# The end plane of the second tile of a group made by ScalarE in a Mamba and table-lookup FFN kernel

## The chip, the cores and the metric

The kernel runs on the 8 cores of one Trainium2 chip, the same program on each. The metric is device time in microseconds of the slowest core. Each core has TensorE (PE), VectorE (DVE), ScalarE (ACT), GpSimd (POOL) and SyncE (SP), which issues most DMAs.

## The reference

Inputs are x (4 x 512 x 512) and a context (4 x 512 x 256). Two blocks follow each other:

```
x = x + mamba(ctx, gate = layernorm(x))     # 512 channels, 16 states, causal convolution of width 4
x = x + ffn(layernorm(x))

ffn:  w = lut[idx]                          # lut: 16 fp32 numbers; idx: int32, 0 to 15
      h = silu(x @ w_gate.T) * (x @ w_up.T) # 1376 x 512 each
      y = h @ w_down.T                      # 512 x 1376
mamba: state = state * exp(delta * A) + delta * u * B;  y = sum over states of state * C
```

The weights of the FFN thus exist only as indices into a table of 16 numbers and are decoded on the chip. Each core computes 256 of the 2048 tokens.

## The kernel before, in words

Setup (to about 43 us of the trace): projection, convolution and the scan's coefficients. Then the scan loop runs over the DS = 16 states n. For each state ScalarE makes four decays (`decay`, line 417), POOL the product of du and the row of B (`state`, line 326), VectorE four scans over 512 columns (`scans`, line 722), TensorE turns the result (`turn`, line 966), and ScalarE weighs it (`weigh`, line 435).

Into this loop the decoding of the weights is woven. It works in tiles s of up to 1024 columns: 22 for gate and up (the last two have 768), then 5 for the down projection. The partitions hold each index twice: the lower 64 for the table's values 0 to 7, the upper 64 for 8 to 15.

- SP loads a tile of int32 indices to `idx_in` (two buffers, line 238).
- `cast(s)` on ScalarE (line 408) writes them as int16 to `idx_s`, with the per-partition bias `below`: 0 on the lower half, -8 on the upper.
- `planes(g, first, last)` on VectorE (lines 628 to 638) handles the tiles of a group at once: eight instructions, for q = 0 to 7, each comparing `idx_s` with the constant q and writing 1 or 0 to `plane[:, q]` in fp16. It waits for the last cast of the group (`idx_cast`), and for each plane until TensorE has done with it (`plane_free`).
- `decode(s)` on TensorE (lines 867 to 885) multiplies, per unit of 512 columns, the eight planes by the eight slices of `table` and sums them in one PSUM bank. `table` (line 623) holds, per partition, the value of the partition's table half for each q, split in two fp16 parts.
- `copy_unit` on ScalarE (line 392, and 396 and 397 for the down tiles) stores the unit as fp16 weights.

Which tiles form a group is fixed by hand: `TILES = (2,) * 10 + (1,) * 5 + (0,)`. After the scans of state n VectorE makes the planes of group n + 1, so groups 1 to 10 have two tiles (planes of 2048 columns; group 10, of 768-column tiles, 1536) and groups 11 to 15 one tile of 1024. Tiles 0 and 1 (group 0) are decoded one by one in the setup. A two-tile group has four units. The order on ScalarE in a step n is written out (lines 489 to 518): the last decay of the state, the copy of unit 1 of group n, `cast` of the second tile of group n + 1, the copies of units 2 and 3, three decays of the next state, two weighings, `cast` of the first tile of group n + 2, the copy of unit 0 of group n + 1. A step of a two-tile group therefore has this order around the change:

```
if (s, k) != (own[0], 0):
    copy_unit(s, k)
if (s, k) == (own[0], 1) and TILES[n] == 2:
    cast(SCAN_STEPS[n] + 1)
```

Behind the scans come the gate, the norm, and the FFN's matmuls (lines 1009 and 1019), beside which six further down tiles are decoded by another method (lines 527 and 770).

In the setup VectorE scales the table (line 605, the fifth `lut_step`), splits the half that a partition needs (lines 616 to 620) and spreads it to `table` (line 623). POOL then halves some biases and weights (lines 292 to 300).

Of the kernel before, what the change touches and what calls it, by code (L numbers as in the profile page):

```python
# [18 lines left out]
ALU = mybir.AluOpType  # L19
# [7 lines left out]
P = 128  # L27
# [5 lines left out]
def mamba_ffn(nc, ctx_t, x_gate, x_own, win_t, conv_w, conv_b, xproj_t, dt_t, dt_b, a_log, d_skip, lut_rep, shape_c,  # L33
# [48 lines left out]
    with ctx:  # L82
# [3 lines left out]
        def sb(name, shape, dt=F32, stack=ctx):  # L86
            return stack.enter_context(nc.sbuf_tensor(name, shape, dt))
# [22 lines left out]
        lut_s = sb("lut_s", [P, NLUT // 2 + NLUT])  # L110
        lut_half, lut_all = lut_s[:, 0:NLUT // 2], lut_s[:, NLUT // 2:]
        lut_d = sb("lut_d", [P, NPAIR])
        lut_hi16 = sb("lut_hi16", [P, NPAIR], F16)
# [47 lines left out]
        with ExitStack() as decoding:  # L161
            plane = sb("plane", [P, PLANES, 2 * KG * P], F16, stack=decoding)
            idx_in = sb("idx_in", [P, 2, KG * P], I32, stack=decoding)
            idx_s = sb("idx_s", [P, 2, 2 * KG * P], I16, stack=decoding)
        xn = sb("xn", [P, TT, KG, 2, HALF])
        xt_hi = sb("xt_hi", [P, KG, TO], F16)
# [9 lines left out]
            x_loaded  # L176
            idxd_loaded half_ready halves_ready proj_half pad_zero setup_act diag_ready skip_diag lut_step table_ready xp_ready xpad_ready v_ready
            vh_ready u_ready xdbl_ready xdbl_copied dt_ready abs_ready relu_ready exp_ready w_ready t_ready ln_ready
# [36 lines left out]
        def offset(s):  # L215
            g = group(s)
            return sum(width(t) for t in range(SCAN_STEPS[g - 1] if g else 0, s))

        def planes_through(g):
# [67 lines left out]
        def _(pool):  # L287
            pool.memset(half[:], -0.5).then_inc(S["half_ready"], 1)
            for et in range(ET):
                pool.memset(xpad[:, et, 0:KC - 1], 0.0).then_inc(S["pad_zero"], 1)  # L290
            pool.wait_ge(S["cb_loaded"], 16)
            pool.tensor_scalar(cb_half, vec[:, 0, :], 0.5, 1.0, ALU.mult, ALU.mult).then_inc(S["halves_ready"], 1)
# [82 lines left out]
        def _(act):  # L375
# [207 lines left out]
        def _(dve):  # L583
# [36 lines left out]
            dve.tensor_tensor(lut_parts[:, :, 1], lut_half, lut_parts[:, :, 0], ALU.subtract).then_inc(step, 1)  # L620

# [244 lines left out]
        def _(pe):  # L866
            def decode(s):
                g, c0 = group(s), offset(s)
                for i, (c, w) in enumerate(units(s)):
                    k = unit_no(s) + i  # L870
                    last = s + 1 == SCAN_STEPS[g] and i + 1 == len(units(s))
                    if k >= 3:
                        pe.wait_ge(S["unit_copied"], k - 2)
                    for q in range(PLANES):
                        if i == 0 and g and s == SCAN_STEPS[g - 1]:
                            pe.wait_ge(S["planes_ready"], planes_through(g - 1) + q + 1)
                        if i == 0 and g == 0:
                            pe.wait_ge(S["planes_ready"], s * PLANES + q + 1)
                        if s == 0 and i == 0:
                            pe.wait_ge(S["table_ready"], 1)  # L880
                        m = pe.matmul(bank[DEC_BANK[k % 3]][:, 0:w], table[:, q, :], plane[:, q, c0 + c:c0 + c + w],  # L881
                                      start=(q == 0), stop=(q == PLANES - 1))
                        if last and q + 1 < PLANES:
                            m.then_inc(S["plane_free"], 1)
                    m.then_inc(S["unit_ready"], 1)
# [238 lines left out]
```

## Time and profile before

| what | value |
|---|---|
| median of 3 timed runs | 249.51 us (249.29 to 251.81) |
| the profiled execution's own time | 249.27 us |
| span of its slowest core (core 4) | 247.5 us (cores: 245.7 to 247.5) |
| busy on core 4: TensorE, VectorE, ScalarE, POOL | 217.3, 228.1, 189.0, 105.3 us |

A row of the profile names the engine, the line of the kernel, the operation, out<-in with shapes and types, and xcount. A timeline row gives start and length in us, of several like instructions together where xcount is above 1; the bracket at its end is the idle time of the engine before it and whose result ended that. In a row of groups the busy time comes first, then the mean of one instruction in ns, then the idle time before. Neighbouring instructions of one engine overlap a little, so that a run of x8 is shorter than eight times one. The granted clock of TensorE is 1.00 at 2.4 GHz and 0.50 at 1.2 GHz.

### The profile page before, as it was taken

Reading aid. Unit: us, or ns where it says so; the run is one execution under the profiler, and the core shown is the slowest. Engines: PE = TensorE matmul, PEld = TensorE weight load, DVE = VectorE, ACT = ScalarE, POOL = GpSimd, SP = SyncE. Lnnn points to the kernel's source line nnn. Section 1 sums busy time; section 2 is a strip of 40 time slices with the busy share of each in tenths; the row PEclk is TensorE's granted clock in tenths of the full one; section 3 lists DMA queues with packets and bytes.
Section 4 is the critical chain, followed back from the end, with each engine's and each line's share of the span. In section 5 each row is a group of like instructions: output and inputs, shape, how many; then the busy total and the mean of one; then the engine's idle time right before and its main releaser. Section 6 shows DMA issues by size and latency. Waiting matters only on the chain.

```text
span 247.5 us, 3272 instructions; the slowest of 8 cores (245.7 to 247.5 us)
## 1 busy us (share of the span) xinstructions
PE 217.3 (88%) x1120; PEld 117.9 (48%) x1120; DVE 228.1 (92%) x359; ACT 189.0 (76%) x302; POOL 105.3 (43%) x62
## 2 busy tenths in 40 slices
PE   7999997399989899899899997777919999999995
PEld 2442343224544344344343543333316888888874
DVE  0699899997999999999999999999998999999962
ACT  2157999964997987988977999999875778879330
POOL 0002650726429458458458577787630011101110
PEclk9999679858999999999999999999785999999999
DMA  5585476253764996995985996975600000000002
GB/s 109 116 259 162 68 213 111 85 160 73 191 171 124 145 280 149 203 250 139 217 205 110 192 226 117 183 142 90 164 1 0 4 0 3 0 0 3 0 4 85
DMA packets 13121, 29.41 MB, mean 119 GB/s; under 512 B 4368, under 2 KB 4752, under 8 KB 13104
## 3 DMA queue, kind: packets, MB, share of 16 engines
q1 hardware_dynamic: 8160, 21.40, 34.0%
q0 software_dynamic: 2016, 7.60, 16.4%
q10 hardware_dynamic: 2928, 0.19, 1.1%
q8 instruction: 9, 0.15, 0.3%
q14 instruction: 8, 0.07, 0.1%
HBM read 22.60 MB, written 0.56 MB: 94 GB/s over the span
## 4 chain that ended last, share of the span: by engine, by line
PE 42%; DVE 37%; ACT 5%; issue 5%; DVEq 0%
DVE plane L637 21%; PE bank L881 18%; PE bank L1009 16%; DVE h L722 10%; PE bank L1019 6%; PE bank L980 1%; ACT idx_s L408 1%; PE bank L986 1%; DVE h L715 1%; DVE du L697 1%; ACT bank L417 1%; DVE delta L686 1%; DVE acc_d L817 1%; DVE delta L692 1%; ACT w_gu L392 1%
## 5 line engine op out<-in xcount | busy, mean ns | idle before, releaser
L881 PE MATMUL bank<-plane,table 128*128 128x512 f16 (+1 forms) x432 | 110.7, 394 | 7.6 <-DVE plane L637 6.5
L326 POOL TENSOR_TENSOR h<-du,b_rows 128x2048 f32<-128x2048 f32 x15 | 67.8, 4523 | 57.2 <-DVE plane L637 47.9
L881 PEld LDWEIGHTS bank<-plane,table 128*128 128x128 f16 x432 | 42.0, 100 | 70.1 <-DVE plane L637 30.3
L722 DVE TENSOR_TENSOR_SCAN h<-bank,h 128x512 f32<-128x512 f32 x64 | 72.9, 1197 | 0.0
L637 DVE TENSOR_SCALAR plane<-idx_s 128x2048 f16<-128x2048 int16 (+2 forms) x136 | 69.4, 575 | 1.8 <-PE bank L881 1.5
L417 ACT ACTIVATE bank<-delta,neg_a 128x512 f32<-128x512 f32 x64 | 41.9, 690 | 0.2 <-DVE h L722 0.2
L392 ACT CAST w_gu<-bank 128x512 f16<-128x512 f32 (+1 forms) x44 | 25.1, 578 | 17.1 <-PE bank L881 16.4
L1009 PE MATMUL bank<-xt_hi,w_gu 128*128 128x256 f16 (+1 forms) x176 | 37.3, 273 | 0.1
L1009 PE MATMUL bank<-xt_lo,w_gu 128*128 128x256 f16 (+1 forms) x176 | 37.2, 272 | 0.0
L966 PE MATMUL bank<-consts,h 128*128 128x128 f32 x128 | 21.0, 287 | 12.5 <-DVE h L722 8.7
L527 ACT ACTIVATE pair<-bit,lut_s,lut_d 128x512 f32<-128x512 int16 x42 | 30.7, 805 | 1.2 <-DVE bit L740 1.2
L408 ACT ACTIVATE idx_s<-idx_in,consts 128x1024 int16<-128x1024 int32 (+1 forms) x27 | 30.7, 1136 | 0.0
L770 DVE COPY_PREDICATED pair<-bits,pair 128x2048 f32<-128x2048 int16 (+2 forms) x18 | 28.4, 1576 | 0.0
L367 POOL TENSOR_TENSOR wd<-pair,wd 128x512 f16<-128x512 f32 x6 | 7.0, 1160 | 41.4 <-ACT wd L535 41.4
L966 PEld LDWEIGHTS bank<-consts,h 128*128 128x128 f32 x128 | 15.2, 143 | 19.5 <-DVE h L722 12.8
L1009 PEld LDWEIGHTS bank<-xt_lo,w_gu 128*128 128x128 f16 (+1 forms) x176 | 17.6, 100 | 1.8
L1009 PEld LDWEIGHTS bank<-xt_hi,w_gu 128*128 128x128 f16 (+1 forms) x176 | 17.3, 100 | 2.4 <-issue 0.3
L435 ACT ACTIVATE y_part<-bank,ct 128x512 f32<-128x512 f32 x28 | 17.6, 680 | 0.1
L1019 PE MATMUL bank<-wd,h_hi 128*128 128x256 f16 (+3 forms) x66 | 14.9, 308 | 0.0
L1019 PE MATMUL bank<-wd,h_lo 128*128 128x256 f16 (+3 forms) x33 | 10.2, 308 | 0.0
L439 ACT COPY xpad<-bank 128x512 f32<-128x512 f32 x4 | 2.3, 586 | 10.2 <-PE bank L891 10.2
L535 ACT CAST wd<-pair 128x512 f16<-128x512 f32 x6 | 3.7, 618 | 7.7 <-DVE pair L770 7.7
(110 smaller groups left out, 213.2 us busy)
## 6 DMA issues: line engine op xcount, KB each, us to landing
idx_in<-in_idx_gu SPq DMA_DIRECT2D x20, 512.0 KB, 5.1
b_rows<-b_scratch SPq DMA_DIRECT2D x8, 512.0 KB, 7.6
acc_d<-y_part POOLq DMA_DIRECT2D x7, 512.0 KB, 9.9
z_t<-y_part POOLq DMA_DIRECT2D x6, 512.0 KB, 7.0
idx_in<-in_idx_dn SPq DMA_DIRECT2D x10, 256.0 KB, 4.8
xg_sb<-in_x_gate SPq DMA_DIRECT2D x1, 1024.0 KB, 10.4
idx_d<-in_idx_dn POOLq DMA_DIRECT2D x1, 768.0 KB, 10.5
idx_in<-in_idx_gu SPq DMA_DIRECT2D x2, 384.0 KB, 4.3
```

The lines of the kernel that those rows point to most:

```text
L326: pool.tensor_tensor(h[:, n % HSLOTS], du[:], b_rows[:, g % 2, n % GRP:n % GRP + 1, :].to_broadcast([P, ET, L]), ALU.mult).then_inc(S["db_ ...
L392: act.copy(w_gu[:, gu_col(s) + c:gu_col(s) + c + w], bank[DEC_BANK[k % 3]][:, 0:w])\
L408: act.activation(idx_s[:, g % 2, c:c + w], idx_in[:, s % 2, 0:w], ACT.Identity, bias=below)\
L417: act.activation(decay_bank(n, et)[:], delta[:, et, :], ACT.Exp, scale=neg_a[:, et, n:n + 1]).then_inc(S["dec_done"], 1)
L527: act.activation(pair[:, j % 2, k, :], bit0[:, j % 2, :], ACT.Identity, scale=lut_d[:, k:k + 1], bias=lut_all[:, 2 * k:2 * k + 1]).then_in ...
L637: dve.tensor_scalar(plane[:, q, c:c + w], idx_s[:, g % 2, c:c + w], float(q), None, ALU.is_equal).then_inc(S["planes_ready"], 1)
L722: dve.tensor_tensor_scan(h[:, n % HSLOTS, et, :], decay_bank(n, et)[:], h[:, n % HSLOTS, et, :], 0.0, ALU.mult, ALU.add).then_inc(S["scan_ ...
L770: dve.copy_predicated(dst[:, :, 0, 0, :], bits[:, i:i + 1, :].to_broadcast([P, k, HID]), dst[:, :, 1, 0, :]).then_inc(S["level"] if i == 2 ...
L881: m = pe.matmul(bank[DEC_BANK[k % 3]][:, 0:w], table[:, q, :], plane[:, q, c0 + c:c0 + c + w], start=(q == 0), stop=(q == PLANES - 1))
L966: m = pe.transpose(bank[TURN_BANK[tt]][:, et * P:(et + 1) * P], h[:, n % HSLOTS, et, OWN + tt * P:OWN + (tt + 1) * P], ident)
L1009: m = pe.matmul(bank[GU_BANK[j % 4]][0:r, part * TO:(part + 1) * TO], w_gu[:, c0 + g * r:c0 + (g + 1) * r], v[:, g, :], start=(k == 0), st ...
L1019: m = pe.matmul(bank[b][:, 0:c1 - c0], v[0:r, j, toks], w[0:r, j, c0:c1], start=(j == 0 and i == 0), stop=(j == JT - 1 and i == 2))
```

## The change

For the second tile of each two-tile group ScalarE makes one of the eight planes itself, from the int32 indices: relu(scale * idx + bias), which is 1 for one index value and 0 for the fifteen others. On the lower half (scale -1, bias 1) that is index 0, on the upper half (scale 1, bias -14) index 15. So that both belong to the same q = 0, the upper half's table is turned by one row: q = 0 stands for 15 there and q = 1 to 7 for 8 to 14, the cast's bias is -7 in place of -8, and VectorE's own plane q = 0 compares with a value per partition (0 or 8). That plane is made last (`PLANE_ORDER`), on the planes of a two-tile group over the first tile only. ScalarE's activation stands in `cast(s)` in front of the cast. POOL makes the four per-partition columns and the turned table half.

```
+        lut_turned = sb("lut_turned", [P, NPAIR])
+        ends = sb("ends", [P, 4])
+        end_scale, end_bias, shift, end_value = (ends[:, i:i + 1] for i in range(4))
+            end_plane = sb("end_plane", [P, 2, KG * P], F16, stack=decoding)
+        PLANE_ORDER = tuple(range(1, PLANES)) + (0,)
+        def by_scalar(s):
+            g = group(s)
+            return g > 0 and TILES[g - 1] == 2 and s == SCAN_STEPS[g - 1] + 1
 # POOL, setup
+            pool.wait_ge(S["consts_loaded"], 16)
+            pool.tensor_scalar(end_scale, below, -0.25, -1.0, ALU.mult, ALU.add).then_inc(S["ends_ready"], 1)
+            pool.tensor_scalar(end_bias, below, 1.875, 1.0, ALU.mult, ALU.add).then_inc(S["ends_ready"], 1)
+            pool.tensor_scalar(shift, below, 0.875, 1.0, ALU.mult, ALU.mult).then_inc(S["ends_ready"], 1)
+            pool.tensor_scalar(end_value, below, -1.0, 1.0, ALU.mult, ALU.mult).then_inc(S["ends_ready"], 1)
+            pool.wait_ge(S["lut_step"], 5)
+            pool.wait_ge(S["ends_ready"], 4)
+            pool.tensor_copy(lut_turned[0:HALF, :], lut_half[0:HALF, :]).then_inc(S["turned_ready"], 1)
+            pool.wait_ge(S["turned_ready"], 1)
+            pool.tensor_copy(lut_turned[HALF:P, 1:NPAIR], lut_half[HALF:P, 0:NPAIR - 1]).then_inc(S["turned_ready"], 1)
+            pool.wait_ge(S["turned_ready"], 2)
+            pool.tensor_copy(lut_turned[HALF:P, 0:1], lut_half[HALF:P, NPAIR - 1:NPAIR]).then_inc(S["turned_ready"], 1)
 # ScalarE, cast(s)
-                act.activation(idx_s[:, g % 2, c:c + w], idx_in[:, s % 2, 0:w], ACT.Identity, bias=below)\
+                if by_scalar(s):
+                    if g >= 3:
+                        act.wait_ge(S["unit_ready"], unit_no(SCAN_STEPS[g - 2]))
+                    act.activation(end_plane[:, g % 2, 0:w], idx_in[:, s % 2, 0:w], ACT.Relu, scale=end_scale,
+                                   bias=end_bias).then_inc(S["end_ready"], 1)
+                act.activation(idx_s[:, g % 2, c:c + w], idx_in[:, s % 2, 0:w], ACT.Identity, bias=shift)\
 # VectorE, setup
-            dve.tensor_copy(lut_hi16[:], lut_half).then_inc(step, 1)
+            dve.wait_ge(S["turned_ready"], 3)
+            dve.tensor_copy(lut_hi16[:], lut_turned[:]).then_inc(step, 1)
 # VectorE, planes()
-                for q in qs:
-                    if g and q + 1 < PLANES:
-                        dve.wait_ge(S["plane_free"], (PLANES - 1) * (g - 1) + q + 1)
+                for p in qs:
+                    q = PLANE_ORDER[p]
+                    if g and p + 1 < PLANES:
+                        dve.wait_ge(S["plane_free"], (PLANES - 1) * (g - 1) + p + 1)
-                    dve.tensor_scalar(plane[:, q, c:c + w], idx_s[:, g % 2, c:c + w], float(q), None,
-                                      ALU.is_equal).then_inc(S["planes_ready"], 1)
+                    own = width(first) if q == 0 and by_scalar(last - 1) else w
+                    dve.tensor_scalar(plane[:, q, c:c + own], idx_s[:, g % 2, c:c + own],
+                                      float(q) if q else end_value, None, ALU.is_equal).then_inc(S["planes_ready"], 1)
 # TensorE, decode(s): the planes in PLANE_ORDER, and
+                        if q == 0 and by_scalar(s):
+                            pe.wait_ge(S["end_ready"], ends_through(s))
+                            moving = end_plane[:, g % 2, c:c + w]
+                        else:
+                            moving = plane[:, q, c0 + c:c0 + c + w]
```

## Rows read from the trace of the kernel before

**Rows 1.** The list of cores: the slowest one
```profile
core 4: 247.5 us, clock 0.945
```

**Rows 2.** Busy time by stretch: PE, PEld, DVE, ACT, POOL (instructions), granted clock, DMA share, GB/s
```profile
88.40:97.80 9.40, 8.55 (x42) 3.94 (x41) 9.40 (x14) 7.92 (x13) 5.79 (x3) 1.00 0.79 224
...
149.90:157.10 7.20, 5.65 (x24) 2.38 (x24) 7.20 (x13) 7.03 (x12) 5.52 (x3) 1.00 0.83 135
```

**Rows 3.** The chain that ended last, one step: start, length, what
```profile
97.80 2.50 DVE plane L637 x4
...
102.85 4.29 PE bank L881 x19
...
107.19 2.51 DVE plane L637 x4
```

**Rows 4.** Timeline of VectorE, the same step: start, length, what
```profile
97.80 5.00 DVE L637 TENSOR_SCALAR plane<-idx_s 128x2048 f16<-128x2048 int16 x8
...
102.71 4.55 DVE L722 TENSOR_TENSOR_SCAN h<-bank,h 128x512 f32<-128x512 f32 x4
```

**Rows 5.** Timeline of ScalarE, the same step and behind the scans
```profile
99.54 1.92 ACT L417 ACTIVATE bank<-delta,neg_a 128x512 f32<-128x512 f32 x3
...
105.00 0.58 ACT L392 CAST w_gu<-bank 128x512 f16<-128x512 f32 x1 [0.26 <-PE bank L881]
...
105.48 1.15 ACT L408 ACTIVATE idx_s<-idx_in,consts 128x1024 int16<-128x1024 int32 x1
...
106.73 0.58 ACT L392 CAST w_gu<-bank 128x512 f16<-128x512 f32 x1
...
181.18 7.16 ACT L527 ACTIVATE pair<-bit,lut_s,lut_d 128x512 f32<-128x512 int16 x10 [1.24 <-DVE bit L740]
```

**Rows 6.** Groups by line and shape: casts and planes (busy us, mean ns | idle)
```profile
L408 ACT ACTIVATE idx_s<-idx_in,consts 128x1024 int16<-128x1024 int32 x25 | 28.8, 1152 | 0.0
...
L637 DVE TENSOR_SCALAR plane<-idx_s 128x2048 f16<-128x2048 int16 x72 | 44.7, 690 | 1.8 <-PE bank L881 1.5 <-ACT idx_s L408 0.3
...
L637 DVE TENSOR_SCALAR plane<-idx_s 128x1024 f16<-128x1024 int16 x56 | 20.7, 430 | 0.0
```

**Rows 7.** VectorE operations without and with per-partition operands: timeline, then groups by shape
```profile
10.04 0.15 DVE L607 TENSOR_SCALAR sc<-lut_i 128x1 f32<-128x1 f32 x1
...
10.10 0.20 DVE L608 TENSOR_SCALAR sc<-lut_i 128x1 f32<-128x1 f32 x1
...
L804 DVE TENSOR_SCALAR xn<-x,nsc 128x1024 f32<-128x1024 f32 x2 | 1.6, 808 | 0.1
...
L729 DVE SCALAR_TENSOR_TENSOR x<-z_t,x 128x1024 f32<-128x1024 f32 x1 | 1.2, 1234 | 0.0
```

**Rows 8.** Timeline of TensorE: the decode matmuls behind the last plane
```profile
102.85 5.35 PE L881 MATMUL bank<-plane,table 128*128 128x512 f16 x24 [0.21 <-DVE plane L637]
```

**Rows 9.** Timelines of VectorE and ScalarE in the first groups
```profile
49.15 4.89 DVE L637 TENSOR_SCALAR plane<-idx_s 128x2048 f16<-128x2048 int16 x8
...
60.02 4.91 DVE L637 TENSOR_SCALAR plane<-idx_s 128x2048 f16<-128x2048 int16 x8 [1.50 <-PE bank L881]
...
69.72 4.91 DVE L637 TENSOR_SCALAR plane<-idx_s 128x2048 f16<-128x2048 int16 x8 [0.31 <-ACT idx_s L408]
...
47.30 1.18 ACT L408 ACTIVATE idx_s<-idx_in,consts 128x1024 int16<-128x1024 int32 x1
...
58.49 1.15 ACT L408 ACTIVATE idx_s<-idx_in,consts 128x1024 int16<-128x1024 int32 x1
```

**Rows 10.** Busy time by stretch: the first group (columns as rows 2)
```profile
50.00:61.00 11.00, 11.00 (x31) 3.48 (x32) 9.50 (x13) 5.89 (x9) 5.36 (x2) 0.65 0.40 111
```

**Rows 11.** Timelines of VectorE and POOL at the start
```profile
9.89 0.24 DVE L605 TENSOR_SCALAR lut_s<-lut_in,lut_i 128x24 f32<-128x24 f32 x1
...
28.02 0.20 POOL L308 TENSOR_SCALAR zsc<-zsc 128x4 f32<-128x4 f32 x1
...
28.67 0.74 DVE L680 SCALAR_TENSOR_TENSOR v_tanh<-v_tanh,v_half 128x512 f32<-128x512 f32 x1 [0.96 <-ACT v_tanh L472]
```

More of the change, by code:

```diff
@@ L176, in mamba_ffn @@
             x_loaded
-            idxd_loaded half_ready halves_ready proj_half pad_zero setup_act diag_ready skip_diag lut_step table_ready xp_ready xpad_ready v_ready
+            idxd_loaded half_ready halves_ready proj_half pad_zero setup_act diag_ready skip_diag ends_ready turned_ready end_ready lut_step table_ready xp_ready xpad_ready v_ready
             vh_ready u_ready xdbl_ready xdbl_copied dt_ready abs_ready relu_ready exp_ready w_ready t_ready ln_ready
@@ L217, in offset, with ends_through @@
             return sum(width(t) for t in range(SCAN_STEPS[g - 1] if g else 0, s))
+        def by_scalar(s):
+            g = group(s)
+            return g > 0 and TILES[g - 1] == 2 and s == SCAN_STEPS[g - 1] + 1
+        def ends_through(s):
+            return sum(by_scalar(t) for t in range(s + 1))
         def planes_through(g):
@@ L290, in _ @@
                 pool.memset(xpad[:, et, 0:KC - 1], 0.0).then_inc(S["pad_zero"], 1)
+            pool.wait_ge(S["consts_loaded"], 16)
[10 more added lines that the diff above has]
+            pool.tensor_copy(lut_turned[HALF:P, 0:1], lut_half[HALF:P, NPAIR - 1:NPAIR]).then_inc(S["turned_ready"], 1)
+            pool.wait_ge(S["turned_ready"], 3)
             pool.wait_ge(S["cb_loaded"], 16)
@@ L407, in cast @@
                     act.wait_ge(S["planes_ready"], planes_through(g - 2))
-                act.activation(idx_s[:, g % 2, c:c + w], idx_in[:, s % 2, 0:w], ACT.Identity, bias=below)\
+                if s == 0:
+                    act.wait_ge(S["ends_ready"], 4)
+                if by_scalar(s):
[4 more added lines that the diff above has]
+                act.activation(idx_s[:, g % 2, c:c + w], idx_in[:, s % 2, 0:w], ACT.Identity, bias=shift)\
                     .then_inc(S["idx_cast"], 1)
@@ L619, in _ @@
             dve.wait_ge(step, 11)
-            dve.tensor_tensor(lut_parts[:, :, 1], lut_half, lut_parts[:, :, 0], ALU.subtract).then_inc(step, 1)
+            dve.tensor_tensor(lut_parts[:, :, 1], lut_turned[:], lut_parts[:, :, 0], ALU.subtract).then_inc(step, 1)
             dve.wait_ge(step, 12)
@@ L631, in planes @@
                 dve.wait_ge(S["idx_cast"], last)
-                for q in qs:
-                    if g and q + 1 < PLANES:
-                        dve.wait_ge(S["plane_free"], (PLANES - 1) * (g - 1) + q + 1)
+                for p in qs:
+                    q = PLANE_ORDER[p]
+                    if g and p + 1 < PLANES:
+                        dve.wait_ge(S["plane_free"], (PLANES - 1) * (g - 1) + p + 1)
                     elif g:
                         dve.wait_ge(S["unit_ready"], unit_no(SCAN_STEPS[g - 1]))
-                    dve.tensor_scalar(plane[:, q, c:c + w], idx_s[:, g % 2, c:c + w], float(q), None,
-                                      ALU.is_equal).then_inc(S["planes_ready"], 1)
+                    if p == 0 and g == 0:
+                        dve.wait_ge(S["ends_ready"], 4)
+                    own = width(first) if q == 0 and by_scalar(last - 1) else w
+                    dve.tensor_scalar(plane[:, q, c:c + own], idx_s[:, g % 2, c:c + own],
+                                      float(q) if q else end_value, None, ALU.is_equal).then_inc(S["planes_ready"], 1)
             def take(i):
@@ L873, in decode @@
                         pe.wait_ge(S["unit_copied"], k - 2)
-                    for q in range(PLANES):
+                    for p, q in enumerate(PLANE_ORDER):
                         if i == 0 and g and s == SCAN_STEPS[g - 1]:
-                            pe.wait_ge(S["planes_ready"], planes_through(g - 1) + q + 1)
+                            pe.wait_ge(S["planes_ready"], planes_through(g - 1) + p + 1)
                         if i == 0 and g == 0:
-                            pe.wait_ge(S["planes_ready"], s * PLANES + q + 1)
+                            pe.wait_ge(S["planes_ready"], s * PLANES + p + 1)
                         if s == 0 and i == 0:
                             pe.wait_ge(S["table_ready"], 1)
-                        m = pe.matmul(bank[DEC_BANK[k % 3]][:, 0:w], table[:, q, :], plane[:, q, c0 + c:c0 + c + w],
-                                      start=(q == 0), stop=(q == PLANES - 1))
-                        if last and q + 1 < PLANES:
+                        if q == 0 and by_scalar(s):
[3 more added lines that the diff above has]
+                            moving = plane[:, q, c0 + c:c0 + c + w]
+                        m = pe.matmul(bank[DEC_BANK[k % 3]][:, 0:w], table[:, q, :], moving,
+                                      start=(p == 0), stop=(p == PLANES - 1))
+                        if last and p + 1 < PLANES:
                             m.then_inc(S["plane_free"], 1)
```

## The prediction

> **What bounds the kernel now.** The list of cores comes first: core 4 is the slowest, 247.5 us long [rows 1]; the execution's own time was 249.27 us, so 1.8 us lie around the span, and the median of the three timed runs is 249.51, 0.24 above it. All stretches below are of core 4. Then the busy time by stretch: in one step of the scan loop (88.4 to 97.8 us) VectorE is busy 9.40 of 9.40 us, TensorE 8.55 at full clock, ScalarE 7.92 [rows 2]. ScalarE seems to have 1.5 us a step to spare, and that is the room the new activation would go into. The chain of waits passes from the planes to 19 decode matmuls and back to the next planes: 97.80, 102.85, 107.19 [rows 3]. VectorE's own timeline has no gap there: eight planes from 97.80, four scans from 102.71, the next planes at 107.19 [rows 4]. So a plane's pitch is 4.91 / 8 = 0.614 us, the scans take 4.48, and the period is 9.39. Both routes end together: the planes' own engine, and the matmul that frees them.
>
> What matters most is where ScalarE's idle time lies. The reader is to see in its timeline that the copy of the group's second unit starts at 105.00 after a wait for TensorE, that the cast of the next group's second tile follows at 105.48 and lasts 1.15 [rows 5], thus ends at 106.63, and that VectorE, which needs that cast, could take it at 107.19. The slack of this wait is 107.19 - 106.63 = 0.56 us. The idle ScalarE time before 105.00 and behind the cast is no part of it.
>
> **The change: what goes.** In the ten two-tile groups the end plane is written over one tile. Means by shape are 690 ns for 2048 elements and 430 for 1024 [rows 6], 0.26 less. The wide one's pitch is 0.076 below its duration (0.690 - 0.614); with the same overlap one of 1024 has pitch 0.354, so the saving is 0.26 in nine groups and, in the tenth, whose tiles have 768 columns, by the same slope 0.75 of it, 0.20.
>
> **What is added on VectorE.** The end plane now compares with a value per partition. Of two neighbouring one-element operations the one with such an operand took 0.20, the other 0.15 [rows 7]: +0.05. Net 0.21 per group of two tiles, and +0.05 (0.06 with the start) for each of the five groups of one tile. That it keeps its fast form the trace doesn't show for 16-bit data. Bounds: 0 extra from below, as no row is quicker for such an operand; from above 1.234 us, the 1024-element operation at plain rate; in between 0.808 for 1024 fp32 elements with two such operands [rows 7], which is clearly not the plain rate. I take +0.05, nearest to the small rows, because the fp32 row shows that such operands leave a fast form in place.
>
> **What is added on ScalarE.** One ramp of 1024 elements from int32, with scale and bias per partition, ten times (the last over 768). A cast with one such operand has pitch 1.04: the slot from 105.48 to 106.73 holds it, and its mean is 1.152 less an overlap of some 0.11. A second operand: activations of 512 elements with one have a pitch of (1.92 - 0.69) / 2 = 0.615, taking 0.69 as the last one's duration, those with two (7.16 - 0.80) / 9 = 0.707 [rows 5]: +0.09. The ramp costs 1.13. Bounds: 1.04 (no surcharge) and 1.3 (the 0.09 doubled for twice the elements, and 0.08 for the output type, which no row shows with this input).
>
> **Where it lies.** The ramp is issued in front of the cast, not behind it, at 105.48. Queued behind it on ScalarE are the cast, then the copies of units 2 and 3; VectorE's next eight planes wait for the cast, and POOL's next product and TensorE's first unit wait for planes. The new period by this loop, from the start T of a group's planes: the last plane is issued at T + 4.30 and ends at T + 4.78 (0.43 + 0.05; before, at T + 5.00 [rows 4]), 0.21 earlier; TensorE, whose 24 matmuls after the last plane have a pitch of (5.35 - 0.39) / 23 = 0.216 [rows 8], ends unit 1 earlier by as much, so the copy starts at T + 7.20 - 0.21 = T + 6.99; with the copy's 0.48, the ramp's 1.13, the cast's 1.15 and 0.03 for the hand-over VectorE starts at T + 9.78. Shorter: 9.39 - 0.21 + 1.13 - 0.56 = 9.75. VectorE's own loop would allow 9.18, so it idles some 0.6 a step. I take +0.37 a step. ScalarE's work of a step is 7.92 + 1.13 = 9.05 us: it fits, so it is the position and not the load that costs.
>
> At this point a rule speaks against the change. ScalarE needs 1.13 us for what VectorE does in 0.26 [rows 5, 6]. The Trainium skill (ScalarE: Activation LUTs, section Rules for kernel authors) says to give relu, max and the like to VectorE, by up to about three times faster in bf16; the trace agrees, with a ratio above four. Read by itself the rule would only forbid the trade where ScalarE is full.
>
> **The first groups.** Group 1's planes start at 49.15, its second cast at 47.30 with 1.18 [rows 9]: slack 0.67, so +0.46. Group 2's start at 60.02 after a wait of 1.50 for TensorE; its cast ran from 58.49 to 59.64 [rows 9]. TensorE is at the lower clock for most of that time (0.65 on the mean [rows 10]) and begins 0.49 later less 0.21; the cast's end moves to about 60.9: shift +1.0. Group 3's start at 69.72 was already released by its cast (0.31 idle [rows 9]), so the whole ramp counts: +1.13 and 0.2 for the later unit 3, total +1.3. Group 4 came 9.30 later before (a little under the 9.39, the step being still led by the cast) and gets 9.76: +1.76. Groups 5 to 9: five times 0.37 = 1.85, total 3.6. Group 10's ramp and cast are 0.22 shorter each: 9.76 - 0.43 = 9.33, total 3.55. Its planes save 0.14: 3.4. Five single groups at +0.06: 3.7. Behind the scans nothing is changed.
>
> **Edits at the start.** VectorE's cast of the table half at about 10.5 now waits for three copies on POOL which begin behind the fifth table step (9.89 + 0.24 [rows 11]); at 0.2 each and 0.1 between (0.20 for a small POOL operation) they end near 11.1, a stall of 0.6. It is hidden by the 0.96 that VectorE waits for ScalarE at 28.67 [rows 11], if ScalarE's chain up to there hangs on TensorE's convolutions and not on VectorE. Price if that cover is gone: 0.6; nothing in it can gain. I take 0. POOL's own later operations (halved biases and weights) move back by about a microsecond, and those who take them are then still in the projections. The narrower tile buffer, the turned order and the extra semaphores cost nothing that I can see: planes are freed in the order in which they are rewritten.
>
> **Sum.** 249.27 + 3.7 = 253.0 for this execution, 253.2 against the median.
>
> **The rivals.**
> *The saving arrives* (the other side). ScalarE's 1.5 us idle a step absorb the ramp, and VectorE's loop of 9.18 rules. It decides at a ramp of 0.56 us or less: only then is the cast no later than VectorE. For it: VectorE is busy all the time, ScalarE not. Against: 1024 elements in an activation never took less than 1.04. Time: ten groups save 2.0 with group 10, +0.3 for the single ones: 249.5 - 1.7 = 247.8. Chance 0.06.
> *The wait is smaller.* The early shifts of groups 1 to 3 (1.3) are swallowed, since TensorE's clock rises at a fixed time and group 2 waited 1.50 for it. Time: 253.2 - 1.3 = 251.9. Against: group 3's release by its own cast. Chance 0.15.
> *The operand per partition costs the end plane its fast form.* Taking 0.81 instead of 0.48, the last plane delays unit 0 and the loop by 0.33 in each two-tile step and by 0.33 on VectorE in the five others: 14 x 0.33 = 4.6, time 257.8; at plain rate 14 x 0.8 = 11 more. Chance 0.08.
> *TensorE loses its clock.* With more gaps (8.55 busy of 9.76) it could fall to the lower level (1.2 GHz), or rise later after group 1. A unit of eight matmuls at twice the pitch takes 3.4 us instead of 1.7, and unit 1 is in the loop: +1.7 for each such step. Against: at 5.65 of 7.20 busy it was granted 1.00 [rows 2]. Time for one step: 254.9. Chance 0.08. The Trainium skill (TensorE: Matmul & The Clock Gate, section A second HAM failure mode) tells of a kernel whose short idle gaps between groups of matmuls brought the lower clock back again and again; this trace does not show that.
> *The forecast*: 0.63.
>
> **The numbers.** Time 253.2. The range goes from 251.4 (ramp 1.04, part of the early shifts gone) to 256.0 (ramp 1.3 in ten groups adds 1.7, and a clock that rises late adds most of another 1.7). Outside lie the saving, the slow operand and half of the smaller wait's lower tail. A measurement of this kernel can tell about 1% from no change. Faster by over 1% (below 247.0): 0.02, of the saving's tail. Within 1% (to 252.0): 0.18, that is the saving's other 0.04, 0.11 of the smaller wait and 0.03 of the forecast. Slower: 0.80.
>
> **What would show it.** VectorE idle of about 0.6 us in front of the planes of groups 3 to 9, released by ScalarE's cast; steps of 9.7 to 9.8; end planes of about 0.48; a ramp of about 1.23 duration; ScalarE still idle before the copy of unit 1; single-tile steps of 7.29 against 7.24. I am wrong if the planes follow the scans without a gap, if the ramp takes half a microsecond, or if the plane with a per-partition value takes 0.8 or more.

## The result, and the profile after

Four runs of the changed kernel have a median of 253.45 us, those of the kernel before beside them 250.66; the ratio is 1.0149, 95% interval 1.0102 to 1.0196 (the quotient of these two medians alone is 1.011). The ratio counts fast runs alone: in others, most often on the chips of the experiments, the cores of one die show a lower granted clock and take some us longer, whatever the kernel, so the experiments are read by the cores that are named and by the steps in the traces. The forecast was 253.2 us, slower. The profiled execution took 252.84 us, the span of its slowest core (core 2) is 251.1 us, those of the others 247.4 to 250.4; their mean is 249.2, against 246.6 before.

One of the middle steps on core 2, busy time by stretch (columns as in [rows 2]):

```profile
81.20:90.90 9.70, 8.81 (x42) 3.94 (x41) 9.17 (x13) 9.03 (x14) 5.68 (x3) 1.00 0.86 215
```

The step is 9.70 us long, not 9.39. VectorE has 9.17 us of work in it and now stands still for the rest; ScalarE has 9.03, as worked out (9.05). TensorE's clock is 1.00 still.

VectorE's timeline of that stretch, the answer to [rows 4]:

```profile
90.63 4.30 DVE L674 TENSOR_SCALAR plane<-idx_s 128x2048 f16<-128x2048 int16 x7 [0.53 <-PE bank L923]
94.85 0.48 DVE L674 TENSOR_SCALAR plane<-idx_s,ends 128x1024 f16<-128x1024 int16 x1
95.25 4.56 DVE L759 TENSOR_TENSOR_SCAN h<-bank,h 128x512 f32<-128x512 f32 x4
100.33 4.31 DVE L674 TENSOR_SCALAR plane<-idx_s 128x2048 f16<-128x2048 int16 x7 [0.53 <-PE bank L923]
```

Seven wide planes, the end plane in 0.48 us, four scans, and in front of the next planes 0.53 us without work. The profile puts them down to TensorE. ScalarE's timeline tells another story; it answers to [rows 5]:

```profile
97.54 0.59 ACT L417 CAST w_gu<-bank 128x512 f16<-128x512 f32 x1 [0.35 <-PE bank L923]
98.02 1.24 ACT L438 ACTIVATE end_plane<-idx_in,ends 128x1024 f16<-128x1024 int32 x1
99.17 1.13 ACT L440 ACTIVATE idx_s<-idx_in,ends 128x1024 int16<-128x1024 int32 x1
100.21 0.57 ACT L417 CAST w_gu<-bank 128x512 f16<-128x512 f32 x1
```

Behind the copy of unit 1 come the ramp (start to start 99.17 - 98.02 = 1.15 us) and the cast, whose end, 99.17 + 1.13 = 100.30, lies 0.03 us before the planes at 100.33. ScalarE's wait of 0.35 in front of the copy is left: it is idle where that helps nobody. TensorE's own timeline agrees with ScalarE's and not with the bracket. The plane that VectorE writes first is freed by the first matmul of unit 3 (`plane_free` in `decode`), the first of these seven; it started 1.26 us before the planes, and one of them lasts 0.4:

```profile
99.07 1.67 PE L923 MATMUL bank<-plane,table 128*128 128x512 f16 x7
```

The chain of waits of the same step, the answer to [rows 3], goes through TensorE too:

```profile
95.39 4.94 PE bank L923 x22
...
100.33 1.90 DVE plane L674 x3
```

And the groups by shape, the answer to [rows 6] and [rows 7] (busy us, mean ns | idle before):

```profile
L674 DVE TENSOR_SCALAR plane<-idx_s 128x2048 f16<-128x2048 int16 x63 | 38.8, 687 | 6.6 <-PE bank L923 5.3 <-ACT idx_s L440 1.3
...
L674 DVE TENSOR_SCALAR plane<-idx_s 128x1024 f16<-128x1024 int16 x49 | 18.6, 439 | 0.0
...
L674 DVE TENSOR_SCALAR plane<-idx_s,ends 128x1024 f16<-128x1024 int16 x16 | 7.7, 483 | 0.0
...
L438 ACT ACTIVATE end_plane<-idx_in,ends 128x1024 f16<-128x1024 int32 x9 | 11.2, 1249 | 0.0
```

The end plane costs 483 ns against 439 for an equal plane with a constant. The ramp takes 1249 ns. The first groups, the answer to [rows 9]:

```profile
49.84 4.30 DVE L674 TENSOR_SCALAR plane<-idx_s 128x2048 f16<-128x2048 int16 x7 [0.42 <-ACT idx_s L440]
...
61.17 4.31 DVE L674 TENSOR_SCALAR plane<-idx_s 128x2048 f16<-128x2048 int16 x7 [2.16 <-PE bank L923]
...
71.21 4.31 DVE L674 TENSOR_SCALAR plane<-idx_s 128x2048 f16<-128x2048 int16 x7 [0.86 <-ACT idx_s L440]
```

The waits of 0.42 and 0.86 are put down to the cast, that of 2.16 to TensorE.

A table of these stretches was made from VectorE's timelines, each number the mean over the eight cores of one profiled execution, in us. For the kernel before there are two executions; the second is e12_before.

| stretch | before | before, second | changed |
|---|---|---|---|
| first scan to planes of group 1 | 5.64 | 5.64 | 6.12 |
| group 1 to 2 | 10.60 | 10.84 | 10.69 |
| group 2 to 3 | 9.69 | 9.69 | 10.04 |
| group 3 to 4 | 9.30 | 9.30 | 9.71 |
| a step, groups 4 to 9 | 9.39 | 9.39 | 9.71 |
| group 9 to 10, 10 to 11 | 9.39, 8.34 | 9.39, 8.34 | 9.28, 8.11 |
| a step of one tile | 7.26 | 7.27 | 7.30 |
| first scan to end of the scans | 136.21 | 136.45 | 138.99 |

Two more executions of the changed kernel (e1_again, e7_again) have 11.10 and 10.84 us from group 1 to 2, and 139.41 and 139.22 in the last line.

### The profile page after: what moved, and what is told of

It is laid out like the page before. It is cut to its first block, busy times and chain, and to the rows that moved or that the text cites. A ratio compares the mean times of both kernels' runs of the same rounds, so it can differ in the third digit from the quotient of the medians.

```text
span 251.1 us, 3294 instructions; the slowest of 8 cores (247.4 to 251.1 us)
## 1 busy us (share of the span) xinstructions
PE 220.0 (88%) x1120; PEld 118.1 (47%) x1120; DVE 227.5 (91%) x359; ACT 199.9 (80%) x312; POOL 110.9 (44%) x69
## 4 chain that ended last, share of the span: by engine, by line
PE 44%; DVE 32%; ACT 8%; issue 6%; DVEq 0%
PE bank L923 21%; DVE plane L674 18%; PE bank L1051 15%; DVE h L759 8%; PE bank L1061 6%; ACT idx_s L440 2%; PE bank L1022 1%; PE bank L1028 1%; ACT w_gu L417 1%; DVE h L752 1%; ACT end_plane L438 1%; ACT bank L449 1%; DVE du L734 1%; DVE delta L723 1%; DVE acc_d L854 1%
## 5 line engine op out<-in xcount | busy, mean ns | idle before, releaser
L923 PEld LDWEIGHTS bank<-plane,table 128*128 128x128 f16 x412 | 40.0, 100 | 71.4 <-DVE plane L674 34.5
L674 DVE TENSOR_SCALAR plane<-idx_s 128x2048 f16<-128x2048 int16 (+2 forms) x119 | 60.8, 577 | 6.7 <-PE bank L923 5.3
L440 ACT ACTIVATE idx_s<-idx_in,ends 128x1024 int16<-128x1024 int32 (+1 forms) x27 | 30.5, 1129 | 0.0
L438 ACT ACTIVATE end_plane<-idx_in,ends 128x1024 f16<-128x1024 int32 (+1 forms) x10 | 12.3, 1226 | 0.0
```

The source lines that it names most:

```text
L674: dve.tensor_scalar(plane[:, q, c:c + own], idx_s[:, g % 2, c:c + own], float(q) if q else end_value, None, ALU.is_equal).then_inc(S["plan ...
```

## The experiments

The runs e1 to e8 were taken on one chip, e9 to e11 on another and e12_before on a third. Medians of the slowest core lie higher on the first two, for the kernel before at 252.82 to 258.91 us. "Cores 4 to 7" is the median over the runs of their mean span.

**The changed kernel again (e1_again, e7_again).** No edit.

> The changed kernel as it is, once more, as the measure for the others on the same chip. Position theory (the ramp stands in front of the cast for which VectorE waits): 1.010 to 1.016 times the kernel before, planes of groups 4 to 9 at 9.70 us from each other, VectorE idle 0.5 us in front of each.

> The changed kernel once more beside them. Position theory: 1.010 to 1.016 of the kernel before, and 1.018 or more of the two versions with the ramp behind the cast.

The first had 261.67 us against 258.66 for the kernel before, the second 256.23 against 252.82. Cores 4 to 7: 249.8 against 246.8 and 249.7 against 246.7, both 1.012. Steps of groups 4 to 9: 9.71 and 9.72 on the mean of all cores. The loss is the same on this chip, with no interval for these quotients. Against the two versions with the ramp behind the cast the second is at 1.020 and 1.021 by cores 4 to 7.

**The ramp behind the cast (e2_behind, e5_behind).**

```
                 if s >= 2:
                     sp.wait_ge(S["idx_cast"], s - 1)
+                    if by_scalar(s - 2):
+                        sp.wait_ge(S["end_ready"], ends_through(s - 2))
...
+                act.activation(idx_s[:, g % 2, c:c + w], idx_in[:, s % 2, 0:w], ACT.Identity, bias=shift)\
+                    .then_inc(S["idx_cast"], 1)
                 if by_scalar(s):
                     if g >= 3:
                         act.wait_ge(S["unit_ready"], unit_no(SCAN_STEPS[g - 2]))
                     act.activation(end_plane[:, g % 2, 0:w], idx_in[:, s % 2, 0:w], ACT.Relu, scale=end_scale,
                                    bias=end_bias).then_inc(S["end_ready"], 1)
-                act.activation(idx_s[:, g % 2, c:c + w], idx_in[:, s % 2, 0:w], ACT.Identity, bias=shift)\
-                    .then_inc(S["idx_cast"], 1)
```

> The ramp stands directly behind the cast of the same tile; SyncE waits for both before it loads over the indices. Position theory: the cast comes 1.13 us earlier, VectorE no longer waits, the step falls from 9.70 to VectorE's own 9.18 us; nine steps of 0.21 under the kernel before and 0.3 given back in the steps of one tile: 247.5 to 248.5 us, 0.980 of the changed kernel. Load theory (ScalarE, at 9.05 us of work a step, has no room for the ramp anywhere): the copies and decays come late instead, the step stays at 9.5 or more, no gain over the changed kernel. TensorE theory (the profile names TensorE as the releaser of the gap): the gap of 0.5 us stays, since TensorE's work is the same.

> The ramp directly behind the cast, once more, to get its time against the kernel before. The profile of the first time had steps of 9.18 us, and on one core one step of 10.0 in which the cast waited for its indices. Position theory: 0.990 to 0.996 of the kernel before (spans of 244 to 245.5 us). Load theory: 1.00 or more.

The profiled execution of the first, VectorE on core 6:

```profile
77.32 4.38 DVE L676 TENSOR_SCALAR plane<-idx_s 128x2048 f16<-128x2048 int16 x7
81.62 0.47 DVE L676 TENSOR_SCALAR plane<-idx_s,ends 128x1024 f16<-128x1024 int16 x1
...
86.50 4.38 DVE L676 TENSOR_SCALAR plane<-idx_s 128x2048 f16<-128x2048 int16 x7
...
96.54 4.30 DVE L676 TENSOR_SCALAR plane<-idx_s 128x2048 f16<-128x2048 int16 x7 [0.79 <-ACT idx_s L437]
```

The planes at 77.32 and 86.50 are 9.18 us apart and have no wait in front of them. The same instructions, with the same work on ScalarE, in another order: so it was not ScalarE's load, and it was not TensorE, whose matmuls are all there. The gap that the profile called TensorE's is gone because the cast comes earlier. Medians are 249.89 and 250.70 us against 258.66 and 252.82; the spread of the first is too wide to read. Cores 4 to 7: 244.8 and 244.7, against 246.8 and 246.7, both 0.992, with no interval.

One step, from 86.50 to 96.54, is 10.04 us long. ScalarE, same core:

```profile
93.48 0.59 ACT L419 CAST w_gu<-bank 128x512 f16<-128x512 f32 x1
95.36 1.15 ACT L437 ACTIVATE idx_s<-idx_in,ends 128x1024 int16<-128x1024 int32 x1 [1.28 <-DMA idx_in<-in_idx_gu]
96.41 1.23 ACT L442 ACTIVATE end_plane<-idx_in,ends 128x1024 f16<-128x1024 int32 x1
```

Here the cast waited 1.28 us for its indices. SyncE may load over a buffer only when the ramp has read it, and that is later now. In the second execution three cores had such waits (0.9 to 1.7 us in all). This is the price of the simple swap. In the changed kernel such a wait was seen once, on one core of e7_again: the ramp waited 0.5 us for its indices and the step took 10.3.

**The ramp two places later (e3_later).** Behind the copy of unit 2; otherwise as in e2_behind.

```
...
+                            if (s, k) == (own[1 % len(own)], 0) and TILES[n] == 2:
+                                ramp(SCAN_STEPS[n] + 1)
...
                     cast(3)
+                    ramp(3)
```

> The ramp stands two places later, behind the copy of unit 2, where ScalarE waited for TensorE in the kernel before (1.14 us a step). Position theory: the same as directly behind the cast, step 9.18 us, 247.5 to 248.5 us; if the copy of unit 2 matters for TensorE's next units, this one is the faster of the two by 0.1 us a step. Load theory: no gain over the changed kernel. TensorE theory: no gain.

Median 256.94 against 258.66 us; cores 4 to 7: 245.4. Steps are 9.18 us where nothing disturbs them. All eight cores had casts that waited for indices, 0.8 to 2.8 us together on a core. My expectation that it would be at least as good as the version right behind the cast was wrong: the later the ramp, the later the loads.

**The ramp from the int16 indices (e6_best).** To free the int32 buffer the ramp reads what the cast has written, and stands behind the copy of unit 2.

```
-            pool.tensor_scalar(end_bias, below, 1.875, 1.0, ALU.mult, ALU.add).then_inc(S["ends_ready"], 1)
+            pool.tensor_scalar(end_bias, below, 1.0, 1.0, ALU.mult, ALU.add).then_inc(S["ends_ready"], 1)
...
-                if by_scalar(s):
-                    if g >= 3:
-                        act.wait_ge(S["unit_ready"], unit_no(SCAN_STEPS[g - 2]))
-                    act.activation(end_plane[:, g % 2, 0:w], idx_in[:, s % 2, 0:w], ACT.Relu, scale=end_scale,
-                                   bias=end_bias).then_inc(S["end_ready"], 1)
...
+            def ramp(s):
+                w, g = width(s), group(s)
+                if g >= 3:
+                    act.wait_ge(S["unit_ready"], unit_no(SCAN_STEPS[g - 2]))
+                act.wait_ge(S["idx_cast"], s + 1)
+                c = offset(s)
+                act.activation(end_plane[:, g % 2, 0:w], idx_s[:, g % 2, c:c + w], ACT.Relu, scale=end_scale,
+                               bias=end_bias).then_inc(S["end_ready"], 1)
...
+                            if (s, k) == (own[1 % len(own)], 0) and TILES[n] == 2:
+                                ramp(SCAN_STEPS[n] + 1)
...
                     cast(3)
+                    ramp(3)
```

> The ramp stands behind the copy of unit 2 and reads the int16 indices that the cast wrote, so that it doesn't hold up the next load of indices. If the late indices of the version before it came from SyncE's wait for the ramp: no cast waits for a DMA on any core, steps 9.18 us throughout, 0.988 to 0.994 of the kernel before. Rival, that those indices were late for another reason (the b_rows transfers beside them): single late casts remain, and the time is that of the version directly behind the cast.

No cast waited for a DMA on any core. VectorE's timeline on core 6, first planes of two groups:

```profile
87.25 4.38 DVE L681 TENSOR_SCALAR plane<-idx_s 128x2048 f16<-128x2048 int16 x7
...
96.43 4.38 DVE L681 TENSOR_SCALAR plane<-idx_s 128x2048 f16<-128x2048 int16 x7
```

ScalarE's, the cast, the next unit's copy and what follows it:

```profile
94.72 1.15 ACT L435 ACTIVATE idx_s<-idx_in,ends 128x1024 int16<-128x1024 int32 x1
95.96 0.59 ACT L417 CAST w_gu<-bank 128x512 f16<-128x512 f32 x1
96.44 1.24 ACT L444 ACTIVATE end_plane<-idx_s,ends 128x1024 f16<-128x1024 int16 x1
```

And the busy time of that step (columns as in [rows 2]):

```profile
87.25:96.43 9.18, 8.54 (x42) 3.95 (x41) 9.18 (x14) 9.05 (x14) 5.77 (x3) 1.00 0.74 184
```

The cast at 94.72 ends at 95.87, and the planes at 96.43 come from VectorE's own pace: 9.18 of 9.18 us busy. ScalarE does 9.05 of 9.18. From the first scan to the end of the scans 134.08 us, against 136.21 and 136.45 before. The median is 250.39 us against 252.82, cores 4 to 7: 244.6 against 246.7 (0.991, no interval). This version beats both kernels, by some 2 us and 5 us. It isn't told apart in time from the simple swap (244.8 and 244.7), whose late casts touched only two or three cores in a profile; what it shows is that the late indices came from SyncE's wait for the ramp, as the same place with the old source (e3_later) had them on all eight.

**No ramp, all planes on VectorE (e4_noramp).** The end plane keeps its operand per partition and is written over both tiles; the turned table stays too.

```
         def by_scalar(s):
             g = group(s)
-            return g > 0 and TILES[g - 1] == 2 and s == SCAN_STEPS[g - 1] + 1
+            return False
```

> No ramp: VectorE makes all eight planes over both tiles, with the turned table, the turned order and the per-partition value in the end plane. This prices the setup and the operand. Position theory: the cast is early again and VectorE sets the pace; 0.05 us for each of 15 end planes in the loop, the stall at the start hidden: 0.8 us over the kernel before, ratio 1.003, step 9.44 us. Rival, that the setup (stall for the turned table) costs what the changed kernel lost: 2 us or more over the kernel before, with the first scan later by as much.

VectorE's timeline, core 6, with the start of a wide end plane between two groups' first planes:

```profile
87.60 4.39 DVE L674 TENSOR_SCALAR plane<-idx_s 128x2048 f16<-128x2048 int16 x7
91.91 0.74 DVE L674 TENSOR_SCALAR plane<-idx_s,ends 128x2048 f16<-128x2048 int16 x1
...
97.05 4.38 DVE L674 TENSOR_SCALAR plane<-idx_s 128x2048 f16<-128x2048 int16 x7
```

The step is 9.45 us, 0.06 above the kernel before, and the wide end plane takes 0.74 where the others take 0.69. From group 3 to the end of the scans 110.96 us against 110.28: 0.7. The first scan starts no later (43.00 us, mean over cores, against 43.13). The median, 259.49 against 258.66, tells nothing with that spread; cores 4 to 7: 247.2 against 246.8. So the setup is hidden, and in the steps the operand costs what was forecast.

**The kernel before with an unread activation (e8_alone).**

```
+            end_plane = sb("end_plane", [P, 2, KG * P], F16, stack=decoding)
...
+                if g > 0 and TILES[g - 1] == 2 and s == SCAN_STEPS[g - 1] + 1:
+                    act.activation(end_plane[:, g % 2, 0:w], idx_in[:, s % 2, 0:w], ACT.Relu, scale=keep,
+                                   bias=below)
                 act.activation(idx_s[:, g % 2, c:c + w], idx_in[:, s % 2, 0:w], ACT.Identity, bias=below)\
```

> The kernel before with nothing but an added activation of the same size and place (int32 to fp16, two per-partition operands, in front of the second cast of each two-tile group); its result is read by nobody. Position theory: only what exceeds the slack of 0.56 us counts, so the step is 9.39 + 1.13 - 0.56 = 9.96 us, VectorE idle 0.57 in front of each group's planes, 254 to 255 us. Load theory (work is what counts): the step grows only where ScalarE is full, 9.39 stays. A theory in which the whole ramp counts would give 10.5.

VectorE's timeline, core 6, first planes of two groups that follow each other, and the cast for the second:

```profile
80.27 4.91 DVE L641 TENSOR_SCALAR plane<-idx_s 128x2048 f16<-128x2048 int16 x8 [0.53 <-PE bank L885]
...
90.18 4.91 DVE L641 TENSOR_SCALAR plane<-idx_s 128x2048 f16<-128x2048 int16 x8 [0.53 <-PE bank L885]
...
89.01 1.14 ACT L412 ACTIVATE idx_s<-idx_in,consts 128x1024 int16<-128x1024 int32 x1
```

9.91 us, where 9.96 was worked out and 9.39 or 10.5 would have been the rivals'. Here too the bracket names TensorE, while the cast ended at 90.15, 0.03 us before the planes. The ratio is 1.0261, 1.0185 to 1.0337; cores 4 to 7: 252.1 against 246.7. That is 5.4 us for ten activations that nobody reads. The mean step over all cores is 10.04: on three cores the granted clock fell once in these steps (below).

**The ramp twice (e11_double).** The second into a tile of its own, unread, also in front of the cast.

```
-            end_plane = sb("end_plane", [P, 2, KG * P], F16, stack=decoding)
+            end_plane = sb("end_plane", [P, 3, KG * P], F16, stack=decoding)
...
+                    act.activation(end_plane[:, 2, 0:w], idx_in[:, s % 2, 0:w], ACT.Relu, scale=end_scale,
+                                   bias=end_bias)
```

> The changed kernel with a second, equal activation behind the ramp and in front of the cast, written to a tile that nobody reads. Position theory: the slack is used up by the first, so all of the second counts: steps of 9.70 + 1.13 = 10.83 us in groups 4 to 9, VectorE idle 1.65 in front of their planes, some 10 us more in all (259 to 260 on the undisturbed die). Load theory: ScalarE has 10.2 us of work in the step then and would set it to about 10.2 to 10.4.

VectorE's timeline, core 4, first planes of two groups:

```profile
73.44 4.30 DVE L676 TENSOR_SCALAR plane<-idx_s 128x2048 f16<-128x2048 int16 x7 [1.66 <-ACT idx_s L442]
...
84.28 4.31 DVE L676 TENSOR_SCALAR plane<-idx_s 128x2048 f16<-128x2048 int16 x7 [1.66 <-ACT idx_s L442]
```

The busy time of the next step by engine (columns as in [rows 2]):

```profile
84.30:95.10 10.80, 9.12 (x42) 3.94 (x40) 9.16 (x12) 10.12 (x15) 5.34 (x2) 1.00 0.85 193
95.10:107.00 11.90, 10.43 (x42) 4.24 (x41) 9.18 (x12) 10.03 (x15) 5.34 (x2) 0.86 0.61 149
```

10.84 us against 10.83, with VectorE idle 1.66 and ScalarE busy 10.12 of 10.8: all of the second activation counts. In the stretch from 95.10 the granted clock was 0.86 and the step 11.9; that happened at least once on every core, and from 212 us on the clock was low on all of them, so the spans (271 to 274 us) hold more than the second activation. The seven cores of the other executions with a mean clock above 0.925 took 259.9 to 262.4 us, where 259 to 260 was expected.

**Only the early or only the late groups in front (e9_early, e10_late).** The version e2_behind, with the ramp in front of the cast for `g <= 3`; e10_late has the two conditions exchanged.

```
-                if by_scalar(s):
+                if by_scalar(s) and g <= 3:
...
                     .then_inc(S["idx_cast"], 1)
+                if by_scalar(s) and g > 3:
...
```

> The ramp in front of the cast in groups 1 to 3 alone, behind it in groups 4 to 10. The prediction gave these three groups a shift of 1.3 us together, on top of what the ramp behind the cast costs. By the trace of the changed kernel it should be less, since TensorE's late clock hides part of it: the planes of group 3 some 0.9 us later, counted from the first scan, than in the version with all ramps behind; steps of 9.18 from group 4 on. Cores of the undisturbed die 0.5 to 1.3 us above that version (244.7).

> The ramp behind the cast in groups 1 to 3, in front of it in groups 4 to 10: steps of 9.70 us from group 4 to 9 against 9.18, six or seven times 0.52 = 3.1 to 3.7 us above the version with all ramps behind, thus most of what the changed kernel loses against it (5.0 on the undisturbed die). If both parts add up, this shift and that of the early groups make the 5.0.

From the first scan to the planes of group 3, mean over the cores: 26.89 us with the early ramps in front, 25.19 without (e6_best 25.18), thus 1.7 and not the 0.9 that I expected. From there to the end of the scans: 112.32 with the late ones in front, 108.90 in e6_best, thus 3.4, as expected. Together 5.1; the changed kernel lies 4.9 to 5.3 above e6_best (138.99, 139.22 and 139.41 less 134.08). The two parts add up. In e9_early the steps from group 4 on were 9.18, but for late casts on four cores (0.8 to 2.0 us a core). The medians of the whole runs (258.91 and 260.08, against 258.91) tell nothing at that spread. Over all runs the cores with a mean clock above 0.925 have a median span of 246.4 (early) and 247.9 (late), beside 246.4 for the kernel before. Against the 244.7 that the expectation started from, taken on the other chip, the early groups cost 1.7 here too, more than the 0.5 to 1.3 expected.

**The kernel before, again (e12_before).**

> The kernel before, for a second profile. Open is why the changed kernel reached group 3 only 0.9 us later than the kernel before (mean over the cores, from the first scan), where the pair of versions that differ in the early ramps alone shows 1.7. If the clock of TensorE rose late in the one profile of before by chance, the stretch from group 1 to group 2 is nearer to 9.9 or 10.2 than to 10.6 here; if it is 10.5 to 10.7 again, the kernel before really is slower there and the turned order of the planes gains something. The steps of groups 4 to 9 are 9.39 either way.

Group 1 to 2 took 10.84 us, more than in the first profile (10.60), so one odd execution of the kernel before did not conceal a growth in the changed kernel's 10.69. That is nearest to the second case of the expectation: the kernel before really is slower in this stretch than the versions with the ramp behind the cast. Its time was 249.67.

## Why the prediction was right, and where not

- *The bound.* Right: the slack of the wait for the cast (0.56 us) set what the ramp costs. e8_alone shows it by itself, e11_double that nothing of a second one is absorbed, e2_behind that the place and not the work costs.
- *The steps of groups 4 to 9.* Forecast +0.37, measured +0.32 (9.71 less 9.39). The ramp was sized right (1.13 by rows, 1.15 measured). The copy of unit 1 started 6.91 us behind the planes (97.54 less 90.63), not 6.99: behind a wait the seven wide planes took 4.22 us up to the start of the end plane (90.63 to 94.85), without one 4.30 (77.32 to 81.62 in e2_behind).
- *VectorE.* The saving of 0.21 a group is real: e6_best has the 9.18 that was worked out. Under the changed kernel it can't be seen, since VectorE waits. The single-tile steps grew by 0.04, for 0.06 forecast.
- *The setup.* Forecast: a stall of 0.6, hidden. VectorE waited 0.34 for the copies, and its later wait for ScalarE shrank with it:

```profile
10.63 0.17 DVE L649 CAST lut_hi<-lut_turned 128x8 f16<-128x8 f32 x1 [0.34 <-POOL lut_turned L314]
...
28.63 0.70 DVE L717 SCALAR_TENSOR_TENSOR v_tanh<-v_tanh,v_half 128x512 f32<-128x512 f32 x1 [0.35 <-ACT v_tanh L504]
```

  Against the 0.96 of [rows 11] 0.35 are left; the first scan starts at 42.99 us on the mean, 43.13 before. The cover was narrower than I made it, as 0.96 less a stall of 0.34 should leave 0.62; it held.
- *The first groups: this term missed.* Group 1 came 0.48 later (0.46 forecast), group 2 to 3 grew by 0.35 (0.3). But "shift +1.0" for group 2 asked for +0.54 in the stretch from group 1 to 2, and there was little or no growth: 10.69, 11.10 and 10.84 in three executions, 10.60 and 10.84 before. I had put the cast's end there by the clock of one core in one execution, and the "60.9" doesn't follow from its own terms: 59.64 + 0.28 + 1.13 is 61.05. Group 3 came 0.9 us later in the first pair of profiles, not 1.3, so the sum was 0.4 too high there; the 0.05 in each of six steps (0.3), group 10, which gave back 0.34 instead of 0.19, and the single groups, 0.2 for 0.3, make it 0.9, by which the scans grew less (2.8 for 3.7; 2.6 on the mean span).
- *The median.* It agrees with the forecast (253.45 for 253.2) better than its terms do, and that is luck. The slowest core moved by 3.6 us in the profiled pair (251.1 less 247.5) and the mean core by 2.6: the cores lie farther apart (3.7 us from end to end, 1.8 before; 2.7 in e12_before, 2.3 to 4.3 in the four runs of the changed kernel). That spread was not in my sum and filled the place of the early groups. The kernel before, too, had a median of 250.66 beside the changed one, not the 249.51 that I added to: between these medians lie 2.8 us, not 3.7. On the chip of e1 to e8 cores 4 to 7 moved by 3.0.
- *The rivals.* "The saving arrives" failed for the reason given, and came true when the order was changed. "The wait is smaller" had the better place, group 2, but gave some 0.4 and not 1.3. The slow operand: no, 483 ns against 439. The lower clock: not in the two-tile steps of the changed kernel. The row that I held against it (5.65 busy of 7.20 at a granted clock of 1.00 [rows 2]) was true of core 4; the same stretch on core 0 of the same execution shows the lower level for a part:

```profile
149.90:157.10 7.20, 6.45 (x24) 2.72 (x24) 7.20 (x13) 6.36 (x10) 5.52 (x3) 0.76 0.90 178
```

The rule weighed against the change (the Trainium skill, ScalarE: Activation LUTs, Rules for kernel authors) says in general to use VectorE for such work, up to about three times faster per element in bf16. The prediction's "ratio above four" isn't a like comparison, as it sets the whole ramp against the part of a wide plane that is saved; by whole instructions of 1024 elements it is 1249 ns against 439, 2.8, and that agrees. The runs are finer on what to do: in front of the cast the trade lost 3 us, behind it the same trade gained 2, as ScalarE's time was free and VectorE's was not.

What stays open: why the stretch from group 1 to 2, 10.6 to 10.8 before, is 9.85 to 10.0 with the ramp behind the cast (e6_best, e2_behind, e5_behind). On half of the cores of e6_best it was 9.2 to 9.3, VectorE's pace, so TensorE was no longer the last there. The granted clock from 50 to 59 us was 0.72 to 0.77 on those and 0.60 to 0.69 on the others; what makes it rise earlier wasn't tried. The turned order of the planes may have a part in it: with it and no ramp the stretch was 10.22 (e4_noramp), with an activation in the old order 11.16 (e8_alone). But the cores of one execution differ by 1.0 to 1.6 us there, so that isn't shown. Nor was the wider spread of the cores looked into.

## What to carry to other kernels

Idle time of an engine is no room for new work; the slack of the one wait behind which the work is put is. Work it out as the consumer's start less the producer's end (here 0.56 us), and put what exceeds it behind the instruction that others wait for, in front of one that waits itself. When a moved reader then frees a buffer later, look at the loads, and let it read a copy if there is one.

## What the runs showed of the hardware

- The gap of 0.53 us was put down to TensorE in the profile, in the waits as in the chain, though the cast ended 0.03 us before the planes; it went away when only the cast moved. A releaser that is named for a wait on several semaphores is worth a look at the other timelines.
- An operand per partition leaves a 16-bit comparison on VectorE in its fast form: 742 ns against 691 for 2048 elements, 483 against 439 for 1024. On ScalarE the ramp with two such operands took 1249 ns, the cast with one 1146, 0.10 us less. The two also differ in function and output type, which no run takes apart. The Trainium skill (ScalarE: Activation LUTs, What ACT_TABLE_LOAD costs) gives about 93 ns for each such operand, and the trace agrees within 10 ns.
- TensorE's granted clock held at 1.00 from 70 to 130 us on all cores in three executions of the changed kernel (after, e1_again, e7_again), with steps of 9.71 us, 8.81 of them busy. With steps of 9.91 (e8_alone) it fell in that stretch to the lower level once on three cores of eight, a mean of 0.83 over ten us; with steps of 10.84 (e11_double), 9.12 busy, on all eight, twice on three of them, one unit then lasting longer and the step 11.9 (10.43 busy, 0.86). So the forecast's rival exists, but farther out. Falls of the clock are no mark of the added work, though: in both profiles of the kernel before and in that of the changed kernel the clock of every core fell at least once between 145 and 182 us (a mean of 0.90 to 0.95 there), in the single-tile steps and right behind them, which are 7.24 to 7.31 us long all the same. The Trainium skill (TensorE: Matmul & The Clock Gate, A second HAM failure mode) tells of such falls where TensorE idles shortly between groups of matmuls. The steps with more idle time agree with that; that the idle time was the cause isn't shown, as five cores of e8_alone had the same steps and no fall.
